# First batch of a graph-convolution and expert kernel: start-up loads, first normalisation, bias parts and first masks reordered

### What is the reference?

```python
def gnn(z, adj):                       # per batch: two graph convolutions
    mask = (adj == 1)                  # the other relation's mask is empty, (adj==1)&(adj!=1)
    deg = maximum(mask.sum(axis=1), 1)[..., None]
    def conv(z, w_rel, w_root, b):
        out = z @ w_root + b
        agg = einsum('bij,bid->bjd', mask, z) / deg
        return out + einsum('bjd,de->bje', agg, w_rel[1])
    return elu(conv(elu(conv(z, w_rel1, w_root1, b1)), w_rel2, w_root2, b2))
x = x + gnn(layernorm(x), adj)
x = x + moe_ffn(layernorm(x))          # gate, top 2 of 16 experts, 128 -> 256 -> 128
```

### What does the change do?

The six convolution weights and bias rows are loaded first and get a semaphore of their own; the matmuls that zero GP and the bias parts wait for these alone. The transpose of `b1rows` and its copy `b1c` move behind step 0. `layernorm1(0)` goes ahead of GpSimd's masks and covers tiles 4 to 7; ScalarE normalises tiles 0 to 3, from `xhat2`. VectorE makes the bias parts before any mask, then for pieces 0 and 1 both the even and the odd block, with a `low` after each; GpSimd makes odd blocks of batch 0 for pieces 2 and 3 alone.

```diff
+        FIRST = 2
@@ SyncE
                 wait(sp, dve_mask, b * PAIRS + p - 1)
-                wait(sp, pool_mask, b * PAIRS + p - 1)
+                if b == 0:
+                    wait(sp, dve_first, p - 1)
+                wait(sp, pool_mask, b * PAIRS + p - 1 - FIRST)
...
-                sp.wait_ge(pool_xh1, b * T)
+                sp.wait_ge(pool_xh1, b * T - QT)
@@ GpSimd
-                for t in range(T):
+                for t in range(QT if b == 0 else 0, T):
                     nc.gpsimd.tensor_scalar(xh1[:, t, :], xb[:, t, :],
...
-                if b > 0:
-                    layernorm1(b)
-                for p in range(PAIRS):
+                layernorm1(b)
+                for p in range(FIRST if b == 0 else 0, PAIRS):
                     mask_odd(b, p, b % 2)
-                    if b == 0 and p == 0:
-                        layernorm1(0)
@@ TensorE
-                    pe.wait_ge(pool_mask, b * PAIRS + p + 1)
+                    if b == 0 and p < FIRST:
+                        pe.wait_ge(dve_first, p + 1)
+                    else:
+                        pe.wait_ge(pool_mask, b * PAIRS + p + 1 - FIRST)
...
-            pe.wait_ge(w_in, 16 * N_SMALL)
+            pe.wait_ge(conv_w_in, 16 * N_CONV)
             for c in range(2):
-                nc.tensor.matmul(GP[:, c * H:(c + 1) * H], zero[:, 0:P], wrel[c][:, 0, :],
-                                 start=True, stop=True)
-            nc.tensor.transpose(GP[:, 2 * H:2 * H + E * FH], b1rows[:], ident[0:E * FH, 0:E * FH]).then_inc(pe_b1, 1)
+                m = nc.tensor.matmul(GP[:, c * H:(c + 1) * H], zero[:, 0:P], wrel[c][:, 0, :],
+                                     start=True, stop=True)
+            m.then_inc(pe_bias, 1)
             for u in range(2):
-                pe.wait_ge(pool_xh1, (u + 1) * QT)
+                if u == 0:
+                    pe.wait_ge(act_xh1, QT)
+                else:
+                    pe.wait_ge(pool_xh1, QT)
                 transposes(xh1, u, u, pe_xT)
...
                 step(i, i % 2)
+                if i == 0:
+                    pe.wait_ge(w_in, 16 * N_SMALL)
+                    nc.tensor.transpose(GP[:, 2 * H:2 * H + E * FH], b1rows[:], ident[0:E * FH, 0:E * FH])\
+                        .then_inc(pe_b1, 1)
@@ ScalarE
+            small = small[2:4] + small[0:2] + small[4:]
+            assert len(small) == N_CONV + N_SMALL
+            for n, (dst, src) in enumerate(small):
+                act.dma_start(dst, src).then_inc(conv_w_in if n < N_CONV else w_in, 16)
...
             ln_rsqrt(1, kinds(0))
-            act.wait_ge(pe_b1, 1)
-            nc.scalar.activation(b1c[:], ...)
+            act.wait_ge(x_in, 16)
+            norm(0, 0, 0, xh1, act_xh1, x_tile(0))
@@ VectorE
             ln_rstd(1, kinds(0))
-            for p in range(2):
-                make_mask(0, p, 0)
-            dve.wait_ge(w_in, 16 * N_SMALL)
-            dve.wait_ge(act_b1, 1)
+            dve.wait_ge(conv_w_in, 16 * N_CONV)
+            dve.wait_ge(pe_bias, 1)
...
-            for u in range(2):
-                low(0, 0, u)
-            for p in range(2, PAIRS):
+            for p in range(FIRST):
+                make_mask(0, p, 0)
+                V.tensor_scalar(mask[0][:, 2 * p + 1, :, :], adj_st[:, p % 2, :, P:2 * P], 1, None,
+                                ALU.is_equal).then_inc(dve_first, 1)
+                low(0, 0, p)
+            for p in range(FIRST, PAIRS):
                 make_mask(0, p, 0)
```

More of the change, by code:

```diff
@@ L177, in gnn_moe_kernel @@
         EARLY = 3
-        w_in = sem("w_in")
+        conv_w_in, w_in = sem("conv_w_in"), sem("w_in")
         pack_in = sem("pack_in")
@@ L193, in gnn_moe_kernel @@
         dve_self = sem("dve_self")
-        pe_b1 = sem("pe_b1")
+        pe_b1, pe_bias = sem("pe_b1"), sem("pe_bias")
         act_b1, act_pack = sem("act_b1"), sem("act_pack")
@@ L201, in gnn_moe_kernel @@
         dve_mask, pool_mask = sem("dve_mask"), sem("pool_mask")
+        dve_first = sem("dve_first")
         dve_var, act_ln, act_rs = sem("dve_var"), sem("act_ln"), sem("act_rs")
         dve_rstd = sem("dve_rstd")
-        pool_xh1, act_xh2 = sem("pool_xh1"), sem("act_xh2")
+        act_xh1, pool_xh1, act_xh2 = sem("act_xh1"), sem("pool_xh1"), sem("act_xh2")
         xh2_kept = sem("xh2_kept")
@@ L259, in gnn_moe_kernel @@
         AHEAD = 3
-        N_SMALL = 11
+        N_CONV, N_SMALL = 6, 5
+        FIRST = 2
         N_DCONST = 10
@@ L327, in _ @@
             sp.wait_ge(dve_mask, NB * PAIRS)
-            sp.wait_ge(pool_mask, NB * PAIRS)
+            sp.wait_ge(pool_mask, NB * PAIRS - FIRST)
             sp.dma_start(pack[:, :, 0:F], w1_d.rearrange("e h f -> h e f")).then_inc(pack_in, 16)
@@ L574, in step @@
                                 pe.wait_ge(act_hT, (i - 1) * 2 + 2)
-                            pe.wait_ge(pool_xh1, (i + 1) * T + (u + 1) * QT)
+                            pe.wait_ge(pool_xh1, (i + 1) * T + u * QT)
                             transposes(xh1, u, u, pe_xT)
@@ L722, in _ @@
                      (b1rows[:], b1_d.rearrange("e (c p) -> (e c) p", p=P))]
-            assert len(small) == N_SMALL
-            for dst, src in small:
-                act.dma_start(dst, src).then_inc(w_in, 16)
+            small = small[2:4] + small[0:2] + small[4:]
+            assert len(small) == N_CONV + N_SMALL
+            for n, (dst, src) in enumerate(small):
+                act.dma_start(dst, src).then_inc(conv_w_in if n < N_CONV else w_in, 16)
             act.preload_act_table_set("natural_log_exp_and_others")
@@ L824, in _ @@
             ln_rsqrt(1, kinds(0))
-            act.wait_ge(pe_b1, 1)
-            nc.scalar.activation(b1c[:], GP[:, 2 * H:2 * H + E * FH].rearrange("p (e c) -> p e c", c=FH),
-                                 ACT.Copy).then_inc(act_b1, 1)
+            act.wait_ge(x_in, 16)
+            norm(0, 0, 0, xh1, act_xh1, x_tile(0))
             for u in range(2):
@@ L833, in _ @@
                 step(i)
+                if i == 0:
+                    act.wait_ge(pe_b1, 1)
+                    nc.scalar.activation(b1c[:], GP[:, 2 * H:2 * H + E * FH].rearrange("p (e c) -> p e c", c=FH),
+                                         ACT.Copy).then_inc(act_b1, 1)
             ln_rsqrt(NB + 3, kinds(NB))
@@ L1256, in _ @@
                 step(i, i % 2)
+                if i == 0:
+                    dve.wait_ge(w_in, 16 * N_SMALL)
+                    dve.wait_ge(act_b1, 1)
             ln_var(kinds(NB))
```

### What does the profiler show before the change?

How to read it: one execution, slowest core, us unless ns; L and a number is a source line. 1 busy time by engine, 2 the same in 40 slices (tenths; PEclk the granted TensorE clock), 3 DMA queues, 4 the chain that set the end, 5 groups by cost and what they waited for, 6 DMA issues and landing times.

```text
span 592.2 us, 13199 instructions
## 1 busy us (share of the span) xinstructions
PE 467.4 (79%) x3793; PEld 447.0 (75%) x3793; DVE 443.2 (75%) x1816; ACT 342.9 (58%) x986; POOL 385.1 (65%) x364
## 2 busy tenths in 40 slices
PE   0487898999999977987949779999998998988000
PEld 0476898989998877977848779999988887878000
DVE  2554796989898989888766665554598988989664
ACT  1122436464554524344435356777899999999643
POOL 1865565555454466677777777777777777377770
PEclk9988999999999989999868699999999999999655
DMA  8597877787868681416935346666666667575321
GB/s 197 180 285 253 302 221 261 242 275 237 281 214 303 213 289 69 154 52 226 304 107 153 110 122 183 185 182 181 186 163 187 180 177 189 139 189 138 102 67 44
DMA packets 124117, 111.66 MB, mean 189 GB/s; under 512 B 8048, under 2 KB 110736, under 8 KB 123920
## 3 DMA queue, kind: packets, MB, share of 16 engines
q1 hardware_dynamic: 114112, 93.34, 50.8%
q0 software_dynamic: 8192, 16.79, 10.3%
q10 hardware_dynamic: 1744, 0.69, 0.8%
HBM read 65.18 MB, written 37.75 MB: 174 GB/s over the span
## 4 chain that ended last, share of the span: by engine, by line
PE 30%; DVE 27%; ACT 17%; issue 12%; POOL 6%; DMA 6%; DVEq 0%; SPq 0%; POOLq 0%; ACTq 0%
PE AG L665 9%; PE AG L504 7%; ACT hid L893 6%; PE AG L682 5%; POOL gath L447 4%; ACT gath L866 4%; DVE vv L1024 4%; DMA adj_st<-in_adj 3%; DVE st L967 3%; DMA xhat<-in_x 2%; PE TR L651 2%; DVE sm L1015 2%; PE GP L682 2%; DVE topi L1083 2%; ACT xn L743 2%
## 5 line engine op out<-in xcount | busy, mean ns | idle before, releaser
L447 POOL DMA_INDIRECT gath<-expert_outputs,pos x128 | 131.2, 1025 | 46.2 <-issue 45.9
L437 POOL DMA_INDIRECT expert_inputs<-xhat,pos x128 | 125.9, 983 | 41.1 <-issue 37.7
L665 PE MATMUL AG<-pack,hid 128*128 x768 | 125.2, 287 | 13.1 <-DVE ysb L1303 6.2
L665 PEld LDWEIGHTS AG<-pack,hid 128*128 128x128 f32 x768 | 104.0, 197 | 21.8 <-issue 21.2
L504 PE MATMUL AG<-zp,mask_even 128*128 128x258 f32 (+1 forms) x512 | 79.7, 300 | 10.4 <-DVE vv L1024 8.9
L504 PE MATMUL AG<-zp,mask_odd 128*128 128x258 f32 (+1 forms) x512 | 79.7, 299 | 8.4 <-DVE vv L1024 5.1
L1303 DVE TENSOR_TENSOR ysb<-AG,pack 128x128 f32<-128x128 f32 x192 | 54.5, 284 | 37.6 <-PE AG L665 37.2
L781 ACT ACTIVATE ee<-vv,neg 128x256 f32<-128x256 f32 x64 | 32.6, 509 | 84.0 <-DVE vv L1024 83.2
L893 ACT ACTIVATE hid<-AG,wc 128x128 f32<-128x128 f32 x216 | 66.3, 370 | 23.2 <-PE AG L682 22.9
L414 POOL TENSOR_SCALAR mask_even<-adj_st 128x1024 fp32r<-128x1024 int32 x16 | 48.1, 3007 | 45.1 <-DMA adj_st<-in_adj 33.5
L504 PEld LDWEIGHTS AG<-zp,mask_even 128*128 128x128 f32 x512 | 67.8, 197 | 12.6 <-issue 11.2
(11 more groups left out here) (145 smaller groups left out, 964.9 us busy)
## 6 DMA issues: line engine op xcount, KB each, us to landing
adj_st<-in_adj SPq DMA_DIRECT2D x32, 1024.0 KB, 6.1
expert_inputs<-zero SPq DMA_DIRECT2D x48, 256.0 KB, 8.0
xs<-expert_inputs SPq DMA_DIRECT2D x48, 256.0 KB
expert_outputs<-ysb SPq DMA_DIRECT2D x48, 256.0 KB
xhat<-in_x SPq DMA_DIRECT2D x8, 512.0 KB, 7.5
xhat<-xn SPq DMA_DIRECT2D x8, 512.0 KB, 3.4
out<-h SPq DMA_DIRECT2D x16, 256.0 KB, 2.3
xb<-xhat SPq DMA_DIRECT2D x7, 512.0 KB, 3.5
```

What stands on the lines that cost most here:

```text
L437: pool.indirect_dma_start(xs_d[g][:, :], bass.IndirectOffsetOnAxis(ap=pos[:, b, k, t:t + 1], axis=0), xhat2[:, b * T + t, :], None).then_i ...
L447: pool.indirect_dma_start(gath[c % 4][:, t * KSEL + k, :], None, y_d[g][:, :], bass.IndirectOffsetOnAxis(ap=pos[:, n // T, k, n % T:n % T ...
L665: m = nc.tensor.matmul(YB[r % 2][:, 0:H], hid[:, r % 4, half, :], pack[:, bass.ds(e, 1), W2C + half * H:W2C + (half + 1) * H] .rearrange(" ...
```

### How fast was the old version?

| | |
|---|---|
| median of 3 runs | 595.16 us (592.29 to 597.69) |
| the profiled execution: its time, its span | 593.95 us, 592.2 us |
| busy share PE, DVE, ACT, POOL | 79%, 75%, 58%, 65% |
| mean granted TensorE clock | 0.929 of full speed |
| TensorE busy, 0 to 15 us | 0.00 us |
| TensorE busy, 15 to 25 us | 4.17 us |
| TensorE busy, 25 to 35 us | 7.77 us |
| TensorE busy, 120 to 180 us | 57.72 us |
| last `nmr` of batch 0 written (DVE) | 9.73 us + 0.17 us |
| last of the six loads wroot, wrel, brow issued | 3.7 us |
| first aggregate matmul | 28.87 us |
| first statistics of batch 1 (DVE) | 33.26 us |

### What was predicted before the run?

The prediction took start-up to bound the kernel, through GpSimd's masks and normalisation and SyncE's ordered loads. Batch 1's x arriving 4.7 us earlier gave 595.2 - 4.7 = 590.5 us, range 586.5 to 595.0.

### What happened to the run time?

The edit saved 1.1% of the run time.

The changed kernel takes 587.1 us (median of 6 runs, 583.83 to 589.26) against 594.86 us (median of 6, 592.29 to 597.69). The two medians lie 7.8 us apart. The ratio of the two kernels is estimated as 0.9893 with a 95% interval of 0.9864 to 0.9923. It is not the quotient of the medians (0.987); by it 6.4 us of 595 are gone, with an interval of 4.6 to 8.1 us. The profiled execution took 586.87 us, with a span of 585.1 us.

A forecast was written before the change was run, and what follows sets the result against it.

The forecast's parts named there:

- What bounds the start: Start-up: GpSimd's odd mask, normalisation and odd mask, then SyncE's issue of piece 3 and batch 1's x, hold the kernel.
- the 8 us by which TensorE aggregates earlier: Start-up: aggregation can start near 21 instead of 28.87 us, a gain of 8 us not kept whole.
- The release: Batch 0: VectorE's masks free piece 1 near 20.8 us, so SyncE issues piece 3 near 20.9 instead of 26.1 us.
- the sum behind it: Loads land at 10.3 us, bias parts run 11.6 to 17.2, six VectorE operations of 0.69 us follow.
- The load of x: Batch 1's x, queued behind piece 2, loses about half a microsecond and arrives near 28.4 us, 4.7 us earlier.
- The same shift from there on: After batch 1's x, the same chain shifted by 4.7 us leads into the full part; little gives back or adds.
- The moved transpose of b1: Behind step 0: the moved b1 transpose hides under the wait for batch 1's last piece.

### Why was the prediction right, and where its sum was off?

**The forecast and the outcome.** The forecast was 590.5 us, 4.7 us less than before, and it gave a change within 1% the larger chance (0.58, against 0.36 for faster by over 1%). The kernel took 587.1 us and gained 1.07% by the ratio (0.77 to 1.36%). The mechanism came out as forecast at the start; the size came out larger, for the reasons below.

**Main cause.** Before, SyncE could issue the last piece of batch 0's adjacency, and the x of batch 1 behind it, only when GpSimd had made the odd mask of the second piece. GpSimd did an odd mask of 3.28 us, the first normalisation of 4.32 us and an odd mask of 2.75 us in turn, until about 26.05 us. The chain of waits of the kernel before shows it:

```profile
15.73 3.28 POOL mask_even L414
...
19.01 4.32 POOL xh L424 x8
23.33 2.75 POOL mask_even L414
...
26.14 0.37 SPq L278
```

VectorE makes an odd mask in 0.69 us, so that after the change the second piece is free at 20.49 us. The start follows that release: the last piece is issued at 20.56 instead of 26.14 us and x of batch 1 is used at 27.85 instead of 33.26 us. Two runs show that this release carries most of the gain. The old kernel with the first two odd masks moved to VectorE, GpSimd's normalisation ahead of its masks and nothing else of the change took 0.9885 of the time before (0.9861 to 0.9909), the same as the whole change (0.9893, 0.9864 to 0.9923). The changed kernel with the last piece held back to 26.49 us, and all else early, took 0.9965 (0.9938 to 0.9992). Two more runs fit: with the first odd masks back on GpSimd the last piece was issued at 22.93 us and the ratio was 0.9948 (0.9911 to 0.9985), and with all small loads awaited at 25.59 us and 0.9981 (0.9947 to 1.0014).

**What bounds the start: right.** The prediction said that GpSimd's chain and SyncE's order hold the start, and that the 8 us by which TensorE aggregates earlier would not be kept whole. TensorE's first aggregate moved by 7.7 us, from 28.87 to 21.19 us. The kernel's time alone cannot tell whether this was kept whole (6.4 us by the ratio, interval 4.6 to 8.1); the runs can. With the last piece held back, TensorE still aggregated at 21.15 us and then waited 9.1 us for VectorE, which stood behind x of batch 1. In the other direction, the run with the masks moved alone aggregates first at 26.22 us and is as fast as the whole change.

**The release: right, for a partly wrong reason.** Predicted near 20.9 us for the issue of the last piece, measured 20.56. Two errors of the sum behind it pull against each other: TensorE could begin at 10.87 and not at 10.3 us, so the bias parts started at 12.17 and not at 11.6 us, and the sum took them at their old 5.65 us, ending at 17.2, while they took 4.08 us and ended at 16.25. Before, GpSimd was at work beside them (normalisation, then masks), after it was idle. One cast took 0.42 us before and 0.29 us after:

```profile
20.49 0.42 DVE L1240 CAST bpart<-biasf 128x256 bf16<-128x256 f32 x1
```

```profile
13.02 0.29 DVE L1253 CAST bpart<-biasf 128x256 bf16<-128x256 f32 x1
```

The first is the timeline of the kernel before, the second that of the kernel after. The 0.95 us won at the end of the bias parts are mostly not in the result, as VectorE then waits 0.23 us for the first piece and 0.81 us for the second. The release is now set by the landing of the second piece, a bound that the prediction did not name.

**The load of x: the step that was mis-sized.** The prediction took half a microsecond off for x queueing behind the third piece: 4.7 us earlier on landing. It measured 5.4 us: the release came 5.6 us earlier and not 5.2, and the load took 6.70 us from issue to end where it took 6.53 before, so that queueing cost 0.2 us.

**The same shift from there on: wrong in its steps, near in its sum.** The prediction held the lead constant up to the stage in which TensorE is full. It first grew and was then partly given back. The lead was 5.4 us at batch 1's statistics and 8.56 us at the issue of batch 2's x (51.95 against 43.39). Between the two marks TensorE ran at a higher granted clock: 1.00 of 2.4 GHz from 36 to 39 us, and 0.85 from 39 to 42, where in the kernel before the share was 0.66 and 0.77 in the same stretches and 0.56 from 48 to 51 us. (After, it fell to 0.50 only between 41 and 41.5 us, 2 us before this x was issued.) The eight matmuls that start the aggregation after batch 1's statistics took 1.20 us, where they took 2.01 before, and eight projections 1.17 us, where they took 2.09:

```profile
36.92 2.01 PE AG L504 x8
...
47.45 2.09 PE TR L486 x8
```

```profile
31.52 1.20 PE AG L508 x8
...
39.81 1.17 PE TR L487 x8
```

The first fence is the chain of waits before, the second the one after. Then 2.0 us went back: x of batch 2 had landed 8.8 us after its issue and not 6.8. The two pieces of 1 MB ahead of it were issued 1.6 us apart, where before they were 3.5 us apart. The other runs fit: x took 8.6 us in the run with all small loads awaited, behind pieces 1.8 us apart (batch 1), 7.0 us behind pieces 2.6 us apart in the run with the masks moved alone (batch 2), and 6.4 to 6.8 us wherever the pieces were issued 2.7 us apart or more. VectorE was bound to the same moment from the other side, as its mask of the last landed piece, slowed beside a mask of GpSimd's, ended at 52.22 us. So batch 2's statistics start 6.6 us earlier, 1.9 us more than the 4.7 us forecast, and the lead is 5.7 to 7.5 us in the eight stores of the second normalisation, to the end of the convolution phase.

That the clock made the lead grow was not tested alone, but the four other kernels go with it, each read from one execution. With the masks moved alone TensorE did not wait ahead of the aggregation that follows batch 1's statistics, the clock stayed at 1.00 from 33 to 45 us, and the lead over the kernel before grew from 5.2 to 7.2 us (x of batch 2 issued at 44.79 us, used at 51.94). With the odd masks back on GpSimd, with all small loads awaited and with the last piece held back, TensorE stood idle for 4.9, 4.2 and 9.1 us there and its first eight aggregate matmuls took 2.06, 1.56 and 2.06 us; the lead did not grow (3.2 to 3.0, -1.6 to -1.7 and -0.2 to 0.0 us). The kernel before had idled 2.70 us, the changed one 2.14 us.

**Parts that brought nothing.** Loading the convolution weights first, normalising on two engines and putting the bias parts ahead of the masks bring nothing that can be measured beside the moved masks (and GpSimd's normalisation ahead of its own masks, which comes with them). With the loads awaited all together the change's gain is within noise of none (0.9981, 0.9947 to 1.0014), because the bias parts then end at 22.5 us in front of the masks. With the first odd masks on GpSimd again, the rest of the change gave 0.9948 (0.9911 to 0.9985), since the early normalisation fills time in which GpSimd waited for its first piece. So the parts are two ways to the same release and do not add up.

**The moved transpose of b1: right.** It takes 0.31 us on TensorE at 45.80 us and its copy ends on ScalarE at 46.68 us, when VectorE has just received the piece for its next mask, for which it had waited 2.83 us.

**What stays open.** With the last piece held back, the milestones up to 59 us are those of the kernel before, and yet by the ratio about 2 us of gain are left (interval 0.5 to 3.7 us; the medians are 0.4 us apart). The profiled executions point behind the convolution phase. From the last store of the second normalisation to the end of the span the kernel before took 277.9 us, the changed kernel 276.5, and the other four 274.9 to 275.8, also the one with the last piece held back, whose last store came 1.3 us later than in the kernel before (315.5 against 314.3 us). So in these executions, one of each kernel, 1.4 to 3.1 us are won in the expert phase, whatever the start-up did; 1.4 of the 7.1 us between the spans before and after are of this kind. No run here tells where they come from.

### What carries over to other kernels?

Ask of an early part not how much sooner it computes but which buffer it frees, for which load, and who stands in order behind that load. The slow engine of a pair that shares a buffer sets the release: here the two odd masks moved from GpSimd (about 3 us each) to VectorE (0.69 us), with nothing else but GpSimd's own order, brought as much as the whole change. Where a bundle of changes moves one release, try each alone, as one of them may do it all and another may only repair what a third has cost.

### What did the runs show of the hardware?

VectorE was slowed by a GpSimd instruction that had just started. A multiply-add of 128x256 bf16 took 0.48 us alone, 1.17 us when a GpSimd mask had started 0.14 us earlier (before: 23.44 against 23.30 us), and 1.14 us in the run with the masks moved alone (23.26 against 23.00 us); the same operation right behind it, still beside that mask, took 0.48 us. An odd-block comparison of VectorE's that began 0.06 us after one of GpSimd's took 1.53 us in place of 0.69:

```profile
50.84 1.53 DVE L1077 TENSOR_SCALAR mask_odd<-adj_st 128x1024 fp32r<-128x1024 int32 x1 [3.52 <-DMA adj_st<-in_adj]
```

```profile
50.78 2.77 POOL L418 TENSOR_SCALAR mask_odd<-adj_st 128x1024 fp32r<-128x1024 int32 x1 [0.84 <-DMA adj_st<-in_adj]
```

Both are of the timeline of the kernel after. Where VectorE's mask began first, as at 15.68 us before GpSimd's at 15.73 us in the kernel before, it took its usual 0.69 us, and GpSimd's took 3.28 us where it took 2.77 us when it had begun first.

How late VectorE began made the difference. In the kernel after, its masks that began 0.03, 0.34 and 0.68 us into one of GpSimd's took 1.55, 1.24 and 0.90 us, and five that began 1.03 to 1.87 us into one took 0.68 or 0.69 us, though GpSimd's mask was still running:

```profile
108.66 1.24 DVE L1077 TENSOR_SCALAR mask_odd<-adj_st 128x1024 fp32r<-128x1024 int32 x1
```

```profile
79.31 0.68 DVE L1077 TENSOR_SCALAR mask_even<-adj_st 128x1024 fp32r<-128x1024 int32 x1
```

```profile
77.55 3.32 POOL L418 TENSOR_SCALAR mask_even<-adj_st 128x1024 fp32r<-128x1024 int32 x1 [1.69 <-DMA adj_st<-in_adj]
```

An estimate from these rows: VectorE is kept back until some 0.9 us after the start of GpSimd's mask, and not to its end. Four masks of VectorE's in that kernel, at 26.13, 94.95, 171.36 and 226.06 us, were slowed (0.84, 0.87, 1.03 and 1.62 us) though they began 1.7 to 3.0 us into one of GpSimd's, which the estimate does not explain.

The Trainium skill, "SBUF — State Buffer", section "Who interferes with whom", says that the two engines share a pair of ports as an exclusive lock and that, where an instruction of VectorE needs the pair, whoever issues first keeps the other out for the whole instruction. The traces agree with it for masks that start almost together, where the order of the starts decides who is slowed. The length does not fit, since VectorE lost about 0.7 to 0.85 us and not the nearly 3 us of GpSimd's instruction, and nothing in the five masks that began 1.03 to 1.87 us behind; here the measurement decides.

TensorE's granted clock was 0.50, the level of 1.2 GHz, from 21 to 27 us in the kernel after, and TensorE had stood idle from 15.8 to 21.19 us: its first eight aggregate matmuls took 2.06 us. In the kernel before it had idled 1.46 us ahead of the same work, the clock stayed at 1.00 and they took 1.20 us. So the earlier start was also the slower one, and off the chain this cost nothing.
